# Cross attention of a perceiver block: the instruction lists of a step reordered on four engines

### Which function is being tuned?

```python
def _gqa(q, k, v):
    scale = 1.0 / np.sqrt(q.shape[-1])
    scores = jnp.einsum('bsghd,btgd->bghst', q, k) * scale
    p = jax.nn.softmax(scores, axis=-1)
    return jnp.einsum('bghst,btgd->bsghd', p, v)
...
# b = 16, s = 64, sc = 1601, g = 8 key groups, hpg = 2 heads in each, d = 128
qx = _fp8_linear_pertensor(ln_out, wqx, wqx_scale, qx_in_scale).reshape(b, s, g, hpg, d)
qx = _ln(qx, qxln_w, qxln_b)
kvx = jnp.einsum('bsi,oi->bso', cond, w_kv_x)
kx, vx = jnp.split(kvx, 2, axis=-1)
kx = _ln(kx.reshape(b, sc, g, d), kxln_w, kxln_b)
vx = vx.reshape(b, sc, g, d)
xout = _gqa(qx, kx, vx).reshape(b, s, nh * d)
cat = jnp.concatenate([core, xout], axis=-1)
catq = _div_clamp_fp8(cat, proj_smooth)          # clip, bf16, fp8
return jnp.einsum('bsi,oi->bso', catq, wproj) * (proj_in_scale * proj_w_scale)
```

### What was edited?

The lists of TensorE, ScalarE and VectorE have the same parts in a new order, and GpSimd gets a list of its own. The four value products left over from the last step stand close together at the start. The key units are projected in the order 0 1 3 6 2 5 4, and the semaphore counts of the projections follow that order; both normalisations now wait for all seven raw units. No instruction of the computation is added or taken out.

```diff
@@ -840,22 +840,28 @@
 
 
 
-        ORDER = [("m", 0), ("sr", 0), ("sc", 0), ("pv", -1, 0), ("pv", -1, 1), ("tr", 0), ("oa", -2), ("m", 1),
-                 ("tr", 1), ("ob", -2), ("pt", 0, 0), ("pv", -1, 2), ("pt", 0, 1), ("m", 2), ("tr", 2), ("pt", 0, 2),
-                 ("pv", -1, 3), ("pt", 0, 3), ("m", 3), ("tr", 3), ("sr", 1), ("sc", 1), ("m", 4), ("pv", 0, 0),
-                 ("tr", 4), ("oa", -1), ("pv", 0, 1), ("m", 5), ("tr", 5), ("ob", -1), ("tr", 6), ("pv", 0, 2),
-                 ("pt", 1, 0), ("m", 6), ("pt", 1, 1), ("pt", 1, 2), ("pv", 0, 3), ("pt", 1, 3)]
-
-        ACT_ORDER = [("sr", 0), ("m", 0), ("tr", 0), ("oa", -2), ("exp", 0), ("m", 1), ("tr", 1), ("pt", 0, 0),
-                     ("pt", 0, 1), ("m", 2), ("tr", 2), ("pt", 0, 2), ("pt", 0, 3), ("m", 3), ("tr", 3), ("sr", 1),
-                     ("m", 4), ("tr", 4), ("oa", -1), ("exp", 1), ("m", 5), ("tr", 5), ("tr", 6), ("pt", 1, 0),
-                     ("m", 6), ("pt", 1, 1), ("pt", 1, 2), ("pt", 1, 3)]
-        DVE_ORDER = [("norm", 0), ("max", 0), ("oa", -2), ("norm", 1), ("m", 0), ("m", 1), ("ob", -2), ("quant", 0),
-                     ("pt", 0, 0), ("pt", 0, 1), ("quant", 1), ("m", 2), ("pt", 0, 2), ("on", -1), ("pt", 0, 3),
-                     ("quant", 2), ("m", 3), ("max", 1), ("quant", 3), ("m", 4), ("oa", -1), ("m", 5), ("quant", 4),
-                     ("ob", -1), ("pt", 1, 0), ("m", 6), ("rs", 0), ("rs", 1), ("rs", 2), ("pt", 1, 1), ("rs", 3),
-                     ("rs", 4), ("pt", 1, 2), ("rs", 5), ("rs", 6), ("on", 0), ("rs", 7), ("rs", 8), ("pt", 1, 3),
-                     ("rs", 9), ("rs", 10)]
+        ORDER = [("m", 0), ("sr", 0), ("sc", 0), ("oa", -2), ("pv", -1, 0), ("tr", 0), ("tr", 1), ("pv", -1, 1),
+                 ("pv", -1, 2), ("m", 1), ("ob", -2), ("pv", -1, 3), ("pt", 0, 0), ("pt", 0, 1), ("m", 3), ("tr", 2),
+                 ("sr", 1), ("sc", 1), ("m", 6), ("pt", 0, 2), ("tr", 3), ("tr", 4), ("m", 2), ("oa", -1),
+                 ("pv", 0, 0), ("tr", 5), ("pt", 0, 3), ("m", 5), ("pv", 0, 1), ("pt", 1, 0), ("tr", 6), ("pt", 1, 1),
+                 ("m", 4), ("pt", 1, 2), ("ob", -1), ("pv", 0, 2), ("pv", 0, 3), ("pt", 1, 3)]
+
+        ACT_ORDER = [("sr", 0), ("oa", -2), ("tr", 0), ("m", 0), ("tr", 1), ("exp", 0), ("m", 1), ("pt", 0, 0),
+                     ("pt", 0, 1), ("m", 3), ("sr", 1), ("tr", 2), ("m", 6), ("pt", 0, 2), ("tr", 3), ("tr", 4),
+                     ("oa", -1), ("m", 2), ("exp", 1), ("pt", 0, 3), ("tr", 5), ("m", 5), ("pt", 1, 0), ("pt", 1, 1),
+                     ("tr", 6), ("m", 4), ("pt", 1, 2), ("pt", 1, 3)]
+
+        DVE_ORDER = [("norm", 0), ("quant", 0), ("oa", -2), ("quant", 1), ("quant", 2), ("max", 0), ("m", 0),
+                     ("norm", 1), ("ob", -2), ("m", 1), ("pt", 0, 0), ("pt", 0, 1), ("on", -1), ("m", 3),
+                     ("pt", 0, 2), ("max", 1), ("oa", -1), ("m", 6), ("m", 2), ("pt", 0, 3), ("quant", 3), ("m", 5),
+                     ("pt", 1, 0), ("pt", 1, 1), ("m", 4), ("pt", 1, 2), ("rs", 0), ("on", 0), ("rs", 1), ("rs", 2),
+                     ("rs", 3), ("rs", 4), ("rs", 5), ("rs", 6), ("rs", 7), ("ob", -1), ("rs", 8), ("pt", 1, 3),
+                     ("rs", 9), ("quant", 4), ("rs", 10)]
+
+        POOL_ORDER = [("k", 0), ("c", 0), ("k", 1), ("c", 1), ("k", 2), ("k", 3), ("k", 4), ("c", 2), ("k", 5),
+                      ("c", 3), ("k", 6)]
+
+        K_ORDER = [o[1] for o in ORDER if o[0] == "m"]
         TP_KINDS = ("sr", "tr", "pt", "oa", "ob")
         TP_STEP = [o for o in ORDER if o[0] in TP_KINDS]
 
@@ -1047,11 +1053,10 @@
                     convert_here = (rows and not (last(t) and j >= SPB)) or (not rows and not last(t))
                     half = jj % 2
                     slot = (j // SPB + 1) % 2 if rows else (j // SPB) % 2
-                    for i in range(KU):
-                        if exists(t, j, ("tr", i)):
-                            split_unit(JK, j + 1, i)
-                        if i >= 2 and i < 6 and convert_here:
-                            n = i - 2
+                    for kind, n in POOL_ORDER:
+                        if kind == "k" and exists(t, j, ("tr", n)):
+                            split_unit(JK, j + 1, n)
+                        if kind == "c" and convert_here:
                             if n == 0 and not (first(t) and j < 2):
                                 if rows:
                                     gp.wait_ge(pv_done, b * 8)
@@ -1085,7 +1090,8 @@
 
             def raw(t, JK, jk, i):
 
-                u = JK * KU + i
+                at = K_ORDER.index(i)
+                u = JK * KU + at
                 n = len(chunks(i)) * 2 * P
                 act.wait_ge(kc_filled, u + 1)
                 if not (isinstance(JK, int) and JK < 1):
@@ -1096,7 +1102,7 @@
                                ).then_inc(kraw_ready, 1)
                 if not (isinstance(JK, int) and u < 2):
                     act.wait_ge(ss_ready, u - 1)
-                act.activation(sq[:, (jk * KU + i) % 2, 0:n], src, ACT.Square).then_inc(sq_ready, 1)
+                act.activation(sq[:, (jk * KU + at) % 2, 0:n], src, ACT.Square).then_inc(sq_ready, 1)
 
             def keep_k(JK, jk, i, bank):
                 u = JK * KU + i
@@ -1137,11 +1143,11 @@
                     act.wait_ge(onT_filled, J * 2 + o[1] + 1)
                     act.activation(onT[:, 0], tp[:, tp_bank(j, o), 0:C], ACT.Copy).then_inc(onThi_ready, 1)
 
-            for i in range(KU):
+            for i in K_ORDER:
                 raw(0, 0, 0, i)
             for i in range(KU):
                 keep_k(0, 0, i, i % TPB)
-                raw(0, 1, 1, i)
+                raw(0, 1, 1, K_ORDER[i])
 
             def tile(t):
                 for j in range(SPT):
@@ -1162,8 +1168,9 @@
             pe.wait_ge(wk_ready, 2)
 
             def project_k(JK, jk, i):
-                u = JK * KU + i
-                if i == 0 and jk % SPB == 0:
+                at = K_ORDER.index(i)
+                u = JK * KU + at
+                if at == 0 and jk % SPB == 0:
 
                     pe.wait_ge(ctxT_ready, 8 * (JK // SPB + 1) if isinstance(JK, int) else JK * 2 + 8)
                 if not (isinstance(JK, int) and u < 1):
@@ -1250,13 +1257,13 @@
                                        [onT[:, p, k * P:(k + 1) * P] for p in range(2)], k == 0, k == KC - 1)
                     ins.then_inc(xo_filled, 1)
 
-            for i in range(KU):
+            for i in K_ORDER:
                 project_k(0, 0, i)
             for i in range(KU):
                 if i >= TPB:
                     pe.wait_ge(kf_ready, i - TPB + 1)
                 transpose_k(0, i, i % TPB)
-                project_k(1, 1, i)
+                project_k(1, 1, K_ORDER[i])
 
             def tile(t):
                 for j in range(SPT):
@@ -1299,8 +1306,9 @@
 
             def square_sum(JK, jk, i):
                 n = len(chunks(i)) * 2
-                v.wait_ge(sq_ready, JK * KU + i + 1)
-                v.tensor_reduce(ss[:, 4 * i:4 * i + n], sq[:, (jk * KU + i) % 2, 0:n * D].rearrange("p (n d) -> p n d", d=D),
+                at = K_ORDER.index(i)
+                v.wait_ge(sq_ready, JK * KU + at + 1)
+                v.tensor_reduce(ss[:, 4 * i:4 * i + n], sq[:, (jk * KU + at) % 2, 0:n * D].rearrange("p (n d) -> p n d", d=D),
                                 X, ALU.add).then_inc(ss_ready, 1)
 
             K_OPS = 1 + RSQRT_OPS
@@ -1329,7 +1337,7 @@
                     if not (isinstance(JK, int) and JK < 1):
                         v.wait_ge(tr_filled, JK * KU)
                 lo, hi = (0, 2 * A_CH) if half == 0 else (2 * A_CH, 2 * CH)
-                v.wait_ge(kraw_ready, 4 + JK * KU + (A_CH // 2 if half == 0 else KU))
+                v.wait_ge(kraw_ready, 4 + (JK + 1) * KU)
                 v.tensor_tensor(kn[:, lo:hi, :], kraw[:, lo:hi, :], rk[:, lo:hi].unsqueeze(2).to_broadcast([P, hi - lo, D]),
                                 ALU.mult).then_inc(kn_ready, 1)
 
```

### What did one profiled run look like?

One profiled execution on the slowest core, in us unless ns is written; L12 is line 12 of the kernel. 1 busy time (PEld: TensorE's weight loads), 2 busy tenths in 40 slices (PEclk: granted clock), 3 DMA queues, 4 the chain that ended last, 5 costly groups with the idle time before them and its releaser, 6 DMA issues. The chain is left out here.

```text
span 2703.0 us, 49677 instructions
## 1 busy us (share of the span) xinstructions
PE 2299.4 (85%) x18258; PEld 1833.9 (68%) x18258; DVE 2032.5 (75%) x4418; ACT 1556.2 (58%) x3133; POOL 1472.4 (54%) x1529
## 2 busy tenths in 40 slices
PE   2888737999999999999999999999999999675566
PEld 1555525877777878787778777777787877553334
DVE  8988845777878787877877787787878777468763
ACT  5767615666666666666666666666666666321211
POOL 3343366666667666676767666666766654250000
PEclk8887759999999999999999999999999999887778
DMA  2010131000110110011010100111011000073100
GB/s 109 40 47 24 47 131 57 27 32 27 52 33 26 34 47 32 27 39 46 26 33 34 45 27 32 35 44 33 34 33 39 20 9 1 28 264 94 35 12 8
DMA packets 74623, 119.41 MB, mean 44 GB/s; under 512 B 21184, under 2 KB 56592, under 8 KB 73360
## 3 DMA queue, kind: packets, MB, share of 16 engines
q1 hardware_dynamic: 74384, 116.23, 12.6%
HBM read 94.20 MB, written 22.02 MB: 43 GB/s over the span
## 5 line engine op out<-in xcount | busy, mean ns | idle before, releaser
L75 PE MATMUL x_kc<-x_wk,x_ctxT 128*128 128x256 f16 x4992 | 624.0, 274 | 49.5 <-POOL x_ctxT L1015 36.7
L1037 POOL TENSOR_TENSOR x_kT<-x_kf,x_kT 128x512 f16<-128x512 f32 (+1 forms) x448 | 625.5, 1396 | 37.3
L75 PE MATMUL x_ox<-x_ctxp,x_pt 128*128 128x256 f16 x4992 | 619.0, 273 | 0.0
L1035 POOL TENSOR_SCALAR x_kT<-x_kf 128x512 f16<-128x512 f32 (+1 forms) x448 | 297.8, 665 | 588.5 <-ACT x_kf L1107 586.7
L75 PEld LDWEIGHTS x_kc<-x_wk,x_ctxT 128*128 128x128 f16 x4992 | 482.0, 98 | 129.4 <-issue 36.8
L75 PEld LDWEIGHTS x_ox<-x_ctxp,x_pt 128*128 128x128 f16 x4992 | 486.2, 98 | 70.4 <-DVE x_on L1368 14.3
L1095 ACT ACTIVATE x_kraw<-x_kc 128x512 f32<-128x512 f32 (+1 forms) x448 | 254.3, 568 | 427.9 <-PE x_kc L75 215.8
L1303 DVE TENSOR_REDUCE x_ss<-x_sq 128x4 f32<-128x512 f32 (+1 forms) x448 | 283.1, 642 | 239.4 <-ACT x_sq L1099 237.9
L1360 DVE TENSOR_TENSOR x_pt<-x_tp,x_pt 128x512 f16<-128x512 f32 (+1 forms) x512 | 297.7, 585 | 108.4 <-ACT x_pt L1134 103.6
L1107 ACT ACTIVATE x_kf<-x_tp,x_hv 128x512 f32<-128x512 f32 (+1 forms) x448 | 330.7, 755 | 75.6 <-PE x_tp L1186 72.2
L1221 PE MATMUL x_tp<-x_ident,x_pb 128*128 128x128 f32 x1664 | 257.2, 274 | 52.7 <-ACT x_pb L1128 50.5
(11 more groups left out here) (238 smaller groups left out, 3077.7 us busy)
## 6 DMA issues: line engine op xcount, KB each, us to landing
x_stage<-in_ctxT SPq DMA_DIRECT2D x32, 800.5 KB, 4.3
x_stage<-in_ctx SPq DMA_DIRECT2D x16, 896.0 KB, 5.1
x_stage<-in_ctx SPq DMA_DIRECT2D x16, 640.0 KB
scr_q<-a_qxT SPq DMA_DIRECT2D x8, 1024.0 KB, 4.1
x_qs<-scr_q SPq DMA_DIRECT2D x16, 512.0 KB, 5.4
scr_x<-x_catx SPq DMA_DIRECT2D x8, 512.0 KB, 2.6
f_area<-in_wprojT SPq DMA_DIRECT2D x4, 1024.0 KB, 10.5
f_cat<-scr_core SPq DMA_DIRECT2D x8, 512.0 KB, 7.5
```

The lines of the kernel that those rows point to most:

```text
L75: last = pe.matmul(out, lhs[i], rhs[j], start=start and n == 0, stop=stop and n == len(parts) - 1)
L1035: gp.tensor_scalar(dst[0], src, 1.0, 0.0, ALU.mult, ALU.add).then_inc(khi_ready, 1)
L1037: gp.tensor_tensor(dst[1], src, dst[0], ALU.subtract).then_inc(kT_ready, 1)
```

### How long did it take before?

| | |
|---|---|
| time, median of 3 | 2706.87 us |
| profiled execution | 2704.8 us, span 2703.0 us |
| TensorE matmuls | 2299.4 us busy (85% of the span) |
| VectorE | 2032.5 us (75%) |
| ScalarE | 1556.2 us (58%) |
| GpSimd | 1472.4 us (54%) |

### What was predicted before the run?

TensorE was taken to bound the kernel in cross attention; 1.45 us of waits won, less 0.5 for a new wait and 0.35 for the quantiser, gave 0.6 us a step, 38 us over 64 steps: 2668 us, range 2625 to 2716.

### Faster or slower?

The edit saved 4.2% of the run time.

The changed kernel takes 2591.76 us (median of 4 runs, 2589.97 to 2592.2) against 2705.91 us for the kernel before (4 runs): ratio 0.9578, 95% interval 0.9567 to 0.9589. That is 114 us less, faster than the whole predicted range of 2625 to 2716 us.

The account below looks back on a forecast made before the run.

Parts of the forecast that it names:

- What bounds the kernel: Middle of cross attention: TensorE bounds, busy 1597.8 of 1680 us at full clock, none of its work removed or added.
- At most 93 us are to be won: TensorE's idle time before probability transposes and the rest of the scores: 1.45 us a step, over 64 steps.
- Both old waits: TensorE's waits before transposes of the probabilities (41.4 us in 1600 us) and rest of the scores (36.0 us) should go.
- The new wait of 0.5 us before the first key transpose in every step: Key unit 4 comes last and late, so the first key transpose waits for VectorE's normalisation, an estimated 0.5 us.
- a chain of 5.8 us: VectorE's reciprocal root and first normalisation, end to end, from 1215.81 to 1220.34 + 1.23 us.
- The quantiser's 0.35 us a step: Every fourth step, quantiser operations delay VectorE's first maximum and last root operation by 2.8 us; half comes through.
- the sum of 0.6 us a step: TensorE's net gain in a cross attention step: 1.45 - 0.5 - 0.35 us, giving 38 us less over 64 steps.
- The slower side that was named: Normalisation a full microsecond late every step, key bank held up, quantiser whole: idle about 2.0 us, 2742 us; slower 0.22.

### Why the prediction had the direction and missed the size

**What bounds the kernel: right.** A step of cross attention without waits takes TensorE 27.88 us, measured in the kernel after; it has the same matmuls before and after. Only its waiting could change, and it fell from 2.11 to 0.19 us a step (step length from 29.99 to 28.07 us). This is the main cause of the gain. Over the stage it is 118.5 us, of which the last stage gave 5.6 us back.

**"At most 93 us are to be won": wrong.** The ceiling was read from the idle times that the profile prints, 1.45 us a step. They start at a computed end of the last matmul that lies 0.16 us behind the moment when the next could start. From start to start the waits were 0.95 us before the transposes of the probabilities, 0.84 us on the mean before the first scores, 0.12 us before the second scores (not printed at all) and some smaller ones in the quantiser's step: 2.11 us with 0.1 us that is placed nowhere, or 135 us in 64 steps. The measured gain of 114 us lies above the stated ceiling.

**Both old waits go: right,** the printed 41.4 and 36.0 us are 0.0 in the kernel after. The reason given for the first, more value products over the exponential, is right inside the new step: with the last two products put back behind the transposes the changed kernel took 2678.7 us, 87 us more. The reason given for the second, a last key transpose that comes earlier against GpSimd's last split, is not enough. With GpSimd's list of before and the full-size key units in natural order the transpose kept its new place, yet the first scores still waited for that split, 0.25 to 1.02 us a step, and the kernel took 2619.2 us.

**The new wait of 0.5 us before the first key transpose in every step: wrong.** It was worked out from a chain of 5.8 us, from the first root operation to the end of the first normalisation, as the kernel before had it. VectorE's timeline after:

```profile
1224.46 0.17 DVE L1321 TENSOR_SCALAR x_ss<-x_ss 128x26 f32<-128x26 f32 x1
...
1226.63 0.19 DVE L1331 SCALAR_TENSOR_TENSOR x_rk<-x_tk,x_rk 128x26 f32<-128x26 f32 x1
1226.74 0.28 DVE L1383 TENSOR_TENSOR x_ys<-x_tp,x_smooth 128x128 bf16<-128x128 f32 x1
...
1227.66 1.23 DVE L1341 TENSOR_TENSOR x_kn<-x_kraw,x_rk 128x1024 f32<-128x1024 f32 x1
```

In the kernel before two subtractions for transposes of the probabilities stood inside this chain:

```profile
1216.63 0.68 DVE L1360 TENSOR_TENSOR x_pt<-x_tp,x_pt 128x512 f16<-128x512 f32 x1
...
1217.63 0.68 DVE L1360 TENSOR_TENSOR x_pt<-x_tp,x_pt 128x512 f16<-128x512 f32 x1
```

And TensorE's first key transposes of the step after:

```profile
1229.33 1.04 PE L1193 MATMUL x_tp<-x_ident,x_kn 128*128 128x128 f32 x8
```

From 1224.46 to 1227.66 + 1.23 us are 4.43 us. The two subtractions, 0.68 us each, are gone from the chain; its first two operations took 0.17 us each and not 0.31 and 0.34; one small operation of 0.28 us came in. The root does start when the step does, as was said, but the normalisation ends 0.44 us before TensorE's transposes start. In three steps of four there is no wait at all.

**The quantiser's 0.35 us a step: oversized.** It was put at half of 2.8 us in one step of four; it costs 0.74 us there, 0.19 us a step. Its third and fifth operations were taken at 1.25 and 1.59 us; in the new places they take 0.43 and 1.22 us.

So the sum of 0.6 us a step should have read 2.11 - 0.19 = 1.92 us. That is 123 us in 64 steps; the stage gained 118.5 us, as the steps at its two ends gained less. The slower side that was named, a late normalisation that starts waits all round the step, did not come.

**What the cause is, and what it isn't.** The kernel is faster because TensorE's waits of 2.11 us a step are gone (0.19 left), and that takes the new step as a whole. Put into the kernel before, its parts are worth next to nothing:

- The value products alone ahead of the transposes: 2694.1 us, 11 us less. The wait of 0.95 us turned into 0.43 us for ScalarE to empty a bank and 0.36 us for the single bank of the key projection.
- The first half of the step alone, on three engines: 2701.9 us, 3 us less. The waits for ScalarE to empty banks went, and that for the single key bank did not (0.36 us in three steps of four); 0.53 us for the normalisation came, also in three steps of four, and the end of the step kept its 0.84 us.
- The end of the step alone, by means other than the change's (three root operations later in VectorE's list, GpSimd's last split before its last piece of the context): 2705.8 us, nothing. The wait went from the scores to the next value product, 0.48 to 0.89 us.

Taken out of the changed kernel, parts cost much: the products' place 87 us, the half-size key unit in fourth place and not last 45 us, and GpSimd's list with the order of the other key units 27 us. The sum, 159 us, is more than the whole gain: each part works only where the others are. The prediction gave the key order and GpSimd's list no term at all. Left open: the change's own end of the step was not put alone into the kernel before, GpSimd's list was not run apart from the order of the full-size key units, and the quantiser's new places were not run alone.

### What carries over to other kernels?

When one engine has nearly all the work and the others feed it through fixed lists, measure its waits from start to start against the same operations elsewhere in the trace where nothing waits; that gives both the time to be won and the floor of a step. A wait removed at one place mostly turned up at the next place where a feeding engine is needed (in three trials here), so look through the whole round of the step, and expect no sum of parts. Mind where a unit of half size stands: in the last place here its 0.65 us less of work came back as 0.65 us of waiting.

### What did the runs show of the hardware?

In these traces VectorE and GpSimd hold each other up over whole operations. In the kernel before, the second normalisation (two inputs) and the subtraction of a split ran into each other:

```profile
1225.29 2.59 DVE L1333 TENSOR_TENSOR x_kn<-x_kraw,x_rk 128x2304 f32<-128x2304 f32 x1
1225.56 3.34 POOL L1037 TENSOR_TENSOR x_kT<-x_kf,x_kT 128x512 f16<-128x512 f32 x1
```

In the kernel after, the subtraction starts first and the normalisation is the one that takes longer:

```profile
1231.67 1.16 POOL L1043 TENSOR_TENSOR x_kT<-x_kf,x_kT 128x512 f16<-128x512 f32 x1
...
1232.35 2.88 DVE L1341 TENSOR_TENSOR x_kn<-x_kraw,x_rk 128x2304 f32<-128x2304 f32 x1
```

The subtraction takes 1.16 us where nothing holds it up and 3.34 us when it starts 0.27 us behind the normalisation; it ends 1.02 us after that does (1227.88 and 1228.90 us). The other way round the normalisation takes 2.88 us and not 2.59, and ends 2.40 us after the subtraction. In the kernel before it ended as long after the other half of the split, which ran when it started (1224.86 to 1225.48, and 1227.88 us). In the groups from 600 us on, the subtraction's mean fell from 1404 to 1087 ns. The Trainium skill says in "SBUF — State Buffer", section "SBUF: two separate sides", that of a VectorE operation with two SBUF inputs and a GpSimd operation that reads SBUF, whichever starts first has the shared port pair for its whole instruction and the other is blocked. These rows agree.

Over the whole span VectorE's busy time fell from 2032.5 to 1938.0 us and GpSimd's from 1472.4 to 1416.5 us, with the same instructions. Part of GpSimd's long rows only changed place, from the subtractions to the conversion of the context (600 to 2100 us, before and then after; busy, mean ns):

```profile
L1009 POOL TENSOR_SCALAR x_ctxT<-x_stage 128x400 f16<-128x400 f32 x75 | 39.6, 528 | 0.0
```

```profile
L1015 POOL TENSOR_SCALAR x_ctxT<-x_stage 128x400 f16<-128x400 f32 x78 | 100.9, 1294 | 0.0
```

Shorter busy times alone don't make the gain: with the last two value products put back behind the transposes the changed kernel has VectorE busy for 1951.2 us and GpSimd for 1418.2 us, and still takes 2678.7 us. No run here says how much of the gain hangs on which operation is held up.
